# An early-fusion transformer block: its token front as one pipeline, with patches and W laid out ahead and the norms on ScalarE

## What was changed

The host lays the image out by patch column (`patches`), transposes W (`wtokT`) and packs the columns of gain, shift and projection biases (`columns`); the transposes of W and of the biases on TensorE go away. The image arrives as eight patch tiles, each with a semaphore of its own, in between W and the text. VectorE measures a tile when it is there; ScalarE normalises patches and tokens by `Identity` with `scale=rstd` and `bias=-mean*rstd`, and scales W by the gain; the shift passes through W as a matmul with the shift as the stationary side. The norms are taken in 14 groups (`NORMS`), with the text and image tiles interleaved with the embedding, and the image's gain and shift take two passes of `scalar_tensor_tensor` where they took three. The order of instructions on ScalarE and VectorE is written out by hand; TensorE puts two token transposes behind each embedding from the fifth on. Attention and the experts keep their instructions.

```diff
...
+    NORMS = [(0, 1), (1, 2), (2, 3), (3, 5), (5, 6), (8, 13), (6, 8), (0, 4), (13, 18), (0, 4), (4, 6), (4, 6), (6, 8), (6, 8)]
...
-        img = shared_a.rearrange("p (c y x) -> p c y x", c=C, y=PS)
+        img = shared_a.rearrange("p (i n) -> p i n", i=NI)
...
+        nmr = sb("nmr", [P, NT])
...
-            sp.dma_start(wtok[:, :, :], A["L0_tok_W"].rearrange("(m p) f -> p m f", p=P)).then_inc(s_ws, 16)
-            for c in range(C):
-                sp.dma_start(shared_a[:, 2048 * c:2048 * (c + 1)],
-                             A["x"][:, c, :, :].rearrange("b (hh y) x -> b hh (y x)", y=PS)).then_inc(s_img[c], 16)
+            def load_patches(i):
+                sp.dma_start(img[:, i, :], A["patches"][i]).then_inc(s_img[i], 16)
+
+            def load_text(j):
+                sp.dma_start(h[0:tile_rows(NI + j), NI + j, :], A["txt"][:, 8 * j:min(8 * j + 8, TXT), :]).then_inc(s_txt[j // 5], 16)
+
+            load_patches(0)
+            load_patches(1)
+            for k in range(2):
+                f = slice(3 * k, 3 * k + 3)
+                sp.dma_start(wT[:, f, :], A["wtokT"][:, f, :]).then_inc(s_ws[k], 16)
+            for i in range(2, 5):
+                load_patches(i)
             sp.wait_ge(d_h0, 1)
-            for j in range(NT - NI):
-                i = NI + j
-                sp.dma_start(h[0:tile_rows(i), i, :], A["txt"][:, 8 * j:min(8 * j + 8, TXT), :]).then_inc(s_txt, 16)
+            for j in range(5):
+                load_text(j)
+            for i in range(5, NI):
+                load_patches(i)
+            for j in range(5, NT - NI):
+                load_text(j)
...
-            pool.wait_ge(d_xn, NT)
+            pool.wait_ge(a_xn, NT)
...
+            act.dma_start(cols[:, :], A["columns"]).then_inc(s_col, 16)
...
+            def root(k):
                 act.wait_ge(d_ve, k + 1)
+                lo, hi = NORMS[k]
                 nc.scalar.activation(sd[:, lo:hi], ve[:, lo:hi], ACT.Sqrt).then_inc(a_sd, 1)
-            for i in range(NI):
-                if i == 3:
-                    act.wait_ge(d_ve, 3)
-                    nc.scalar.activation(sd[:, NI:NT], ve[:, NI:NT], ACT.Sqrt).then_inc(a_sd, 1)
-                if i == 5:
-                    act.wait_ge(s_wt2, 16 * 5)
-                    nc.scalar.copy(w16[:, 0, :, :, :], wqkv[:, :, :, :]).then_inc(a_w16, 1)
+
+            def patch_norm(k, i):
+                act.wait_ge(d_rs, k + 1)
+                if i >= 2:
+                    act.wait_ge(p_tT, i - 1)
+                nc.scalar.activation(tokn[:, i % 2, :], img[:, i, :], ACT.Identity, bias=nmr[:, i:i + 1],
+                                     scale=rstd[:, i:i + 1]).then_inc(a_tok, 1)
+
+            def keep_tT(i):
                 act.wait_ge(p_tT, i + 1)
                 if i >= 2:
                     act.wait_ge(p_emb, i - 1)
                 nc.scalar.copy(tT[:, i % 2, :], ps[:, 2048 + 1024 * (i % 2):2048 + 1024 * (i % 2) + FC * P]).then_inc(a_tT, 1)
 
+            def token_norm(k, n):
+                i = ORDER[n]
+                act.wait_ge(d_rs, k + 1)
+                if n >= 2:
+                    act.wait_ge(p_xT, n - 1)
+                nc.scalar.activation(xn[:, n % 2, :], h[:, i, :], ACT.Identity, bias=nmr[:, i:i + 1],
+                                     scale=rstd[:, i:i + 1]).then_inc(a_xn, 1)
+
+            def keep_xT(n):
+                i = ORDER[n]
+                act.wait_ge(p_xT, n + 1)
+                for k in range(KD):
+                    last = nc.scalar.copy(flat_tile(xnT[:, 0, :, :], i)[:, k], tile_flat(bank(2 + n % 2, D), i)[:, k])
+                last.then_inc(a_xT, 1)
+
+            root(0)
+            patch_norm(0, 0)
+            root(1)
+            patch_norm(1, 1)
+            keep_tT(0)
+            act.wait_ge(s_col, 16)
+            for f in range(FC):
+                act.wait_ge(s_ws[f // 3], 16)
+                nc.scalar.activation(wTg[:, f, :], wT[:, f, :], ACT.Copy, scale=gain[:, f:f + 1]).then_inc(a_wt, 1)
+            root(2)
+            patch_norm(2, 2)
+            keep_tT(1)
+            root(3)
+            patch_norm(3, 3)
+            keep_tT(2)
+            patch_norm(3, 4)
+            keep_tT(3)
+            root(4)
+            patch_norm(4, 5)
+            keep_tT(4)
+            root(5)
+            token_norm(5, 0)
+            token_norm(5, 1)
...
+            token_norm(8, 7)
+            act.wait_ge(s_wt2, 16 * 5)
+            nc.scalar.copy(w16[:, 0, :, :, :], wqkv[:, :, :, :]).then_inc(a_w16, 1)
...
+            keep_xT(16)
+            keep_xT(17)
...
-            for c in range(C - 1):
-                dve.wait_ge(s_img[c], 16)
-                for i in range(NI):
-                    V.bn_stats(st[:, i, c, :], img[:, c, :, PS * i:PS * (i + 1)])
-            dve.wait_ge(s_img[C - 1], 16)
...
+            def patch_stats(i):
+                dve.wait_ge(s_img[i], 16)
+                for c in range(C):
+                    last = V.bn_stats(st[:, i, c, :], img[:, i, D * c:D * (c + 1)])
+                return last
...
+            def measure(k, stats, parts):
+
+                if stats is not None:
+                    link(stats)
+                lo, hi = NORMS[k]
                 for i in range(lo, hi):
-                    last = V.bn_stats(st[:, i, C - 1, :], img[:, C - 1, :, PS * i:PS * (i + 1)])
+                    last = V.bn_aggr(mv[:, i, :], st[:, i, 0:parts, :].rearrange("p a b -> p (a b)"))
+                link(last)
+                V.tensor_scalar(ve[:, lo:hi], mv[:, lo:hi, 1], EPS, None, ALU.add).then_inc(d_ve, 1)
+
+            def invert(k):
+                dve.wait_ge(a_sd, k + 1)
+                lo, hi = NORMS[k]
+                link(V.reciprocal(rstd[:, lo:hi], sd[:, lo:hi]))
+                V.scalar_tensor_tensor(out=nmr[:, lo:hi], in0=mv[:, lo:hi, 0], scalar=-1.0, in1=rstd[:, lo:hi],
+                                       op0=ALU.mult, op1=ALU.mult).then_inc(d_rs, 1)
+
+            def take_embed(i):
+                dve.wait_ge(p_emb, i + 1)
+                link(V.tensor_tensor(h[:, i, :], bank(i % 2, D), crow, ALU.add))
+                V.bn_stats(st[:, i, 0, :], h[:, i, :]).then_inc(d_emb, 1)
...
+            def gain_and_shift(lo, hi):
...
+                    last = V.scalar_tensor_tensor(out=h[:, i, :], in0=h[:, i, :], scalar=mv[:, i, 0:1], in1=rows[:, G2, :],
+                                                  op0=ALU.subtract, op1=ALU.mult)
                 link(last)
                 for i in range(lo, hi):
-                    last = V.bn_aggr(mv[:, i, :], st[:, i, :, :].rearrange("p a b -> p (a b)"))
-                link(last)
-                V.tensor_scalar(ve[:, lo:hi], mv[:, lo:hi, 1], EPS, None, ALU.add).then_inc(d_ve, 1)
-                dve.wait_ge(a_sd, wait)
-                link(V.reciprocal(rstd[:, lo:hi], sd[:, lo:hi]))
-
-            def patch_norm(i):
-                if i >= 2:
-                    dve.wait_ge(p_tT, i - 1)
-                V.tensor_scalar(tokn[:, i % 2, :].rearrange("p (c y x) -> p c y x", c=C, y=PS),
-                                img[:, :, :, PS * i:PS * (i + 1)],
-                                mv[:, i, 0:1], rstd[:, i:i + 1], ALU.subtract, ALU.mult).then_inc(d_tok, 1)
-
-            def take_embed(i):
-                dve.wait_ge(p_emb, i + 1)
-                link(V.tensor_tensor(h[:, i, :], bank(i % 2, D), crow[:, :], ALU.add))
-                V.bn_stats(st[:, i, 0, :], h[:, i, :]).then_inc(d_emb, 1)
-
-            def norm_begin(lo, hi):
-
+                    last = V.scalar_tensor_tensor(out=h[:, i, :], in0=h[:, i, :], scalar=rstd[:, i:i + 1], in1=rows[:, B2, :],
+                                                  op0=ALU.mult, op1=ALU.add)
+                last.then_inc(d_g, 1)
...
+            def take_xT(n):
+                dve.wait_ge(a_xT, n + 1)
+                i = ORDER[n]
+                for k in range(KD):
+                    last = V.tensor_tensor(flat_tile(xnT[:, 1, :, :], i)[:, k], tile_flat(bank(2 + n % 2, D), i)[:, k],
+                                           flat_tile(xnT[:, 0, :, :], i)[:, k], ALU.subtract)
+                last.then_inc(d_xT, 1)
...
+            measure(0, patch_stats(0), C)
+            invert(0)
+            measure(1, patch_stats(1), C)
+            invert(1)
+            measure(2, patch_stats(2), C)
+            invert(2)
+            patch_stats(3)
+            measure(3, patch_stats(4), C)
             dve.wait_ge(p_cr, 1)
             dve.wait_ge(s_row, 16 * 3)
-            link(V.tensor_tensor(crow[:, :], bank(3, D), rows[:, BTOK, :], ALU.add))
-            dve.wait_ge(s_txt, 16 * (NT - NI))
-            for i in range(NI):
-                if i + 2 < NI:
-                    patch_norm(i + 2)
-                if i == 1:
-                    for j in range(NI, NT):
-                        last = V.bn_stats(st[:, j, 0, :], h[:, j, :])
-                    link(last)
-                    norm_begin(NI, NT)
-                if i == 2:
```

(257 more changed lines are left out.)

133 lines of the change are left out of this document (22 added, 111 removed).

## The program it belongs to

```python
def reference(x, txt, ...):
    # tokens: x (16, 3, 128, 128) in patches of 16x16 -> 64 tokens of 768 values per image
    t = x.reshape(B, C, h, P, w, P).transpose(0, 2, 4, 3, 5, 1).reshape(B, h * w, P * P * C)
    t = einsum('bnp,dp->bnd', layernorm(t, ln1_g, ln1_b), W) + b
    h = concatenate([layernorm(t, ln2_g, ln2_b), txt], axis=1)      # txt (16, 77, 256); h (16, 141, 256)
    # attention: 16 heads of 16, causal
    x = layernorm(h)
    q, k, v = x @ wq + bq, x @ wk + bk, x @ wv + bv
    h = h + softmax(causal(q @ k.T / 4)) @ v @ wp + bp
    # feed-forward: the best 2 of 8 experts for each token, by softmax(X @ Wg + bg)
    X = layernorm(h)
    expert = silu((X @ W1 + b1) * (X @ W3 + b3)) @ W2 + b2
    return h + (weighted sum of the two chosen experts) @ Wf + bf
```

## Where the time went without the edit

| | |
|---|---|
| median of 3 runs | 645.35 us (644.2 to 647.0) |
| the profiled execution | 639.63 us, span 637.7 us |
| busy, share of the span | TensorE 80%, VectorE 66%, ScalarE 50%, GpSimd 43% |
| first projection matmul (line 1258) starts | 98.11 us |
| granted TensorE clock over the span | 0.893 |

### One profiled run, no edit

The page is one execution under the profiler, slowest core; times in us unless marked ns, Lnnn a source line. Parts: engine busy times, 40 slices in busy tenths (PEclk is TensorE's granted clock), DMA queues, the critical chain, the costliest instruction groups (busy, mean ns, idle before and its releaser), DMA issues.

```text
span 637.7 us, 14562 instructions
## 1 busy us (share of the span) xinstructions
PE 508.8 (80%) x5314; PEld 331.7 (52%) x5314; DVE 421.5 (66%) x925; ACT 321.5 (50%) x604; POOL 275.5 (43%) x306
## 2 busy tenths in 40 slices
PE   2397248962898888889779527999999999999878
PEld 1386114541555555556468513566666666666446
DVE  1765974544788888787667794766666666666235
ACT  2031164530778687776822501656566565656243
POOL 9201000016465555544410604888886666664100
PEclk9599558995799989898998658999999999999989
DMA  8800001579376567731210304565556556555194
GB/s 216 219 2 0 1 1 21 209 173 287 94 159 126 127 134 159 136 103 46 71 32 0 133 17 134 165 214 183 208 198 206 197 180 219 184 184 195 60 289 113
DMA packets 48339, 86.02 MB, mean 135 GB/s; under 512 B 6442, under 2 KB 35220, under 8 KB 47892
## 3 DMA queue, kind: packets, MB, share of 16 engines
q0 software_dynamic: 14288, 52.31, 25.4%
q1 hardware_dynamic: 33536, 32.42, 20.5%
q10 hardware_dynamic: 452, 0.40, 0.3%
HBM read 67.59 MB, written 17.38 MB: 133 GB/s over the span
## 4 chain that ended last, share of the span: by engine, by line
PE 52%; ACT 14%; DVE 13%; DMA 10%; SPq 5%; issue 4%; POOL 0%; POOLq 0%; DVEq 0%; ACTq 0%
PE ps L1514 17%; PE ps L1534 9%; ACT arena L694 4%; DMA qk_scratch<-weights 3%; DMA weights<-in_x 3%; PE ps L1524 3%; ACT xn L689 3%; PE ps L1210 2%; PE ps L1444 2%; PE ps L1258 2%; PE ps L1578 2%; DVE shared_c L908 2%; PE ps L1365 2%; PE ps L1506 1%; PE ps L1275 1%
## 5 line engine op out<-in xcount | busy, mean ns | idle before, releaser
L1514 PE MATMUL ps<-weights,shared_c 128*128 x516 | 125.2, 379 | 0.8 <-ACT shared_c L742 0.8
L747 ACT COPY arena<-ps 128x1024 f16<-128x1024 f16 x43 | 43.5, 1012 | 50.9 <-PE ps L1524 50.9
L1514 PEld LDWEIGHTS ps<-weights,shared_c 128*128 128x128 f16 x516 | 47.0, 98 | 41.7 <-issue 1.3
L1534 PE MATMUL ps<-weights,arena 128*128 x516 | 64.5, 274 | 2.4 <-ACT arena L747 2.4
L610 POOL DMA_INDIRECT y_scratch<-shared_c,dst_i x43 | 43.0, 999 | 40.1 <-DVE shared_c L1125 35.0
L1534 PEld LDWEIGHTS ps<-weights,arena 128*128 128x128 f16 x516 | 46.5, 97 | 25.2 <-issue 19.1
L1365 PE MATMUL ps<-identb,onesb 128*128 128x512 bf16 x182 | 57.8, 412 | 0.0
L583 POOL DMA_INDIRECT shared_c<-x_scratch,src_i x43 | 41.2, 959 | 37.0 <-DVE tab L1108 24.5
L595 POOL DMA_INDIRECT arena<-in_b,tab x43 | 47.9, 1115 | 13.1 <-issue 13.1
L689 ACT ACTIVATE xn<-ps,shift 128x512 f32<-128x512 f32 x32 | 22.4, 700 | 58.2 <-PE ps L1275 58.0
L742 ACT COPY shared_c<-ps 128x512 f16<-128x512 f16 x43 | 25.2, 586 | 51.3 <-PE ps L1506 51.3
(11 more groups left out here) (248 smaller groups left out, 1205.4 us busy)
## 6 DMA issues: line engine op xcount, KB each, us to landing
stage<-in_L_ffn_W POOLq DMA_DIRECT2D x24, 256.0 KB, 3.1
weights<-in_L_ffn_W POOLq DMA_DIRECT2D x24, 256.0 KB, 3.7
qk_scratch<-weights SPq DMA_DIRECT2D x8, 564.0 KB
arena<-qk_scratch SPq DMA_DIRECT2D x32, 141.0 KB, 4.8
weights<-in_x SPq DMA_DIRECT2D x3, 1024.0 KB, 15.1
v_scratch<-weights SPq DMA_DIRECT2D x17, 136.0 KB, 4.1
x_scratch<-shared_c SPq DMA_DIRECT2D x3, 768.0 KB, 3.7
arena<-qk_scratch SPq DMA_DIRECT2D x32, 70.5 KB, 5.0
```

Source lines behind the costliest of these rows:

```text
L747: nc.scalar.copy(sT[:, t.z, :, :, :].rearrange("p s m n -> p (s m n)"), bank(2).bitcast(fp16)).then_inc(a_sT, 1)
L1514: last = mm(o, xt[:, z, x, k, :], wres[:, s, bass.ds(e, 1), c:c + HID].rearrange("p e n -> p (e n)"), start=(k + x + s == 0), stop=(k == K ...
L1534: last = mm(o, sT[:, t.z, x, m, :], wres[:, s, bass.ds(e, 1), c:c + D].rearrange("p e n -> p (e n)"), start=(m + x + s == 0), stop=(m == M ...
```

## On the chip

New time over old: 0.9605, so faster.

The kernel after the change takes 619.97 us (median of 4 runs, 617.74 to 622.22) against 645.29 before: a ratio of 0.9605, 95% interval 0.9565 to 0.9646. The profiled execution took 617.74 us with a span of 616.0, where before had 637.7.

A forecast was written before the change was run, and what follows sets the result against it. The prediction took the front before the projections as the bound: VectorE's work ending at 67 us, TensorE's chain near 70, with stalls about 73. That is 25 us earlier, so 645 - 25 = 620 us, range 611 to 631.

The forecast's parts named there:

- What the front saves reaches the end: Attention and experts start from the projections with unchanged instructions, so time saved before the first projection matmul should reach the end whole.
- The pace of the embeddings would hold: TensorE embeds eight patch tiles at 3.25 us each, plus some token transposes and waits, from about 16 to near 48.
- the feared case: Handoffs between ScalarE and VectorE starve TensorE before the projections: clock at half, front 14 us later, 659 us; slower 0.03.
- the starved case: TensorE short of work: embeddings about 5.2 us for 2.59, last norms queued behind, front 14 us later, 659 us; slower 0.03.
- The projections at 73, 25 us earlier: With some stalls in the fixed orders, the first projection matmul starts at about 73 us instead of 98.11.
- its three terms: TensorE before the projections: embeddings start at about 16 us, end near 48, then the remaining work until about 73.
- The tail behind the embeddings: After embeddings end near 48: a last norm chain and four image tiles, low parts 1.29 us each, to near 70.
- the room left for stalls: Allowance for stalls in the engines' fixed orders, moving the projections' start from near 70 to about 73 us.
- The sum 645 - 25 = 620: Whole kernel: time before, 645 us, less 25 us for the earlier projections gives 620 us.
- VectorE's work as the bound behind the first embedding: VectorE before the projections: 47 us of work remaining at about 20 us would end at 67 without a stall.
- some 55 us of work on VectorE: VectorE before the projections: loses about 13 us of norms, gains 7 of short operations, keeps about 55 us.
- VectorE would be held until 20 us by the last row parameters and the shift's product: At the kernel's start VectorE can do only some 8 us of its work until these are there, at about 20 us.

## Afterwards

### Why the prediction was right in the time, and where it was off

**The main cause.** The projections (the first matmuls to queries and keys) start at 77.18 us for 98.11, because the first embedding (the product of the first patch tile with W) starts at 18.05 us for 33.65: that is 15.6 of the 20.9 us, and the stretch behind it is 5.3 us shorter (59.1 for 64.5). With the new kernel made to wait for the whole image, which landed at 24.3 us, the first embedding started at 35.3, the projections at 96.1, and the time was that of before (642.4 us, ratio 0.9989, interval 0.9958 to 1.0019). Early arrival alone does not do it: in the kernel before, with only the image laid out and loaded by patch, the projections started 4.1 us earlier (94.0), since ScalarE took the root of the last six tiles' variance ahead of the first tile's copy. Nor does the rest without the early arrival: with the image awaited as a whole and W's work issued first, they started 5.2 us earlier than before (92.9). Added, these two give 9.3 us; together the parts of the change give 20.9. So tiles that land one by one pay in full only with the rest of the change. That the part of the rest which counts most is the order, in which the first tile's work stands ahead of anything that needs the last, is read from that trace of ScalarE; the order was not changed alone.

**What the front saves reaches the end: right.** The stretch from the first projection to attention's output projection took 226.3 us for 226.5, and the next one 54.8 in both. In the six runs of the experiments the first of these took 229.2 to 231.9 us, for a reason that is not shown, so their times do not follow the start of the projections to the microsecond.

**The pace of the embeddings would hold, and TensorE would not be starved by the handoffs from ScalarE and VectorE: right in the main.** Six of the last seven embeddings take about 2.75 us, and the granted clock between 20 and 50 us is 0.94. A little of the feared case came: TensorE stood idle for 1.49 and 2.00 us until ScalarE's norm and copy came, and the embedding behind the second wait took 4.51 us at a granted clock of 0.63. The eight took 32.2 us from first to last; the forecast had allowed 32. The price given for the starved case, 14 us, does not come out of its own numbers: eight embeddings at 5.2 us for 2.59 are 21 us.

**The projections at 73, 25 us earlier: off by 4 us, the step that failed.** Two of its three terms were short by 2 us each. The first embedding was put at 16 us and came at 18.05, behind the second half of W at 12.7 us and a product of the shift that takes 5.46 us. The forecast had not asked at which clock this product would run. The windows of the product show it; first the kernel after, then the run with the norms on VectorE, then the kernel before with the image by patch:

```profile
12.79:18.25 5.46, 5.46 (x13) 4.38 (x14) 3.55 (x12) 3.16 (x6) 5.24 (x22) 0.50 1.06 304
```

```profile
18.24:21.93 3.69, 3.69 (x14) 3.13 (x14) 2.86 (x9) 1.50 (x4) 3.18 (x12) 0.75 1.04 311
```

```profile
19.73:22.60 2.87, 2.85 (x12) 2.19 (x12) 2.87 (x10) 0.00 (x0) 2.28 (x10) 1.00 1.13 242
```

The granted clock (the number before the last two) was 0.50, 0.75 and 1.00, and the time 5.46, 3.69 and 2.87 us. In the kernel after, TensorE was busy for only 1.75 of the 6.4 us ahead of the product; the twelve products of `ones` by `ident` that the change puts at its start, whose results go nowhere, had ended at 6.35 us. As an estimate from these rows, at the upper level the first embedding would have come near 15.5 us. The tail behind the embeddings was put at 25 us and took 27. It was to hold four image tiles of 1.29 us each; all eight were split there, 9.9 us, and part of that went into the room left for stalls.

The sum 645 - 25 = 620 met the measured 619.97 by luck. The traces show 21.7 us less span, not 25: the traced execution of before took 639.63 us, 5.7 under its median, that of after 617.74, 2.2 under. The kernel before ran at medians of 642.85 and 645.42 us in two later series of 13 runs, so a few microseconds between the medians are scatter. The prediction also set its terms side by side without saying that most of the gain would lie ahead of the first embedding.

**VectorE's work as the bound behind the first embedding: right in kind, though the norms taken off it paid only in part.** The forecast of some 55 us of work on VectorE before the projections was met with 53.8. With eight operations of 0.44 us (3.5 in all) left out of the image's second norm, the stretch behind the first embedding fell by 3.6 us. With all norms put back on VectorE it grew by 3.7 us, though VectorE was then busy there for 8 us more: its waits took up the rest. So the offload to ScalarE is worth 3.7 us there, and another 3.7 ahead of the first embedding for a reason that the prediction did not know (below). The interleaving of the token norms with the embeddings is worth 2.7 us: with stages put back and the norms left on ScalarE, the projections started at 79.9.

**VectorE would be held until 20 us by the last row parameters and the shift's product: right in time, wrong in reason.** VectorE took the product at 19.17 us without having waited for it. The product had ended at 18.25, and the last of the row parameters had landed at about 13 us (issued at 2.2, 11.0 to landing). VectorE had stood idle for 5.43 us until the third patch tile landed at 14.0, and then measured tiles up to the fifth, which landed at 17.6.

What stays open: how much of the 15.6 us is the host's transposed W. In the kernel before, W was transposed and copied out at about 9.6 us, long before the image was there, so the transposes were not on that path. The scaling of W and the product of the shift were: VectorE came to them only behind the first two tiles' norms, and they filled 25.5 to 33.8 us. The new order without the host's transposes was not run. The times of the runs scatter too far to place any of these shares to a microsecond; they rest on one trace each.

### What to carry to other kernels

Look for the first piece of work that the long stretch behind it waits for, and ask on each engine whether an instruction that needs the last piece of data stands ahead of it: loading in pieces paid 4 us with the old order, and the new kernel lost 16 to 19 us when it had to wait for the whole image. A stretch that runs as a chain passes a late start on in full (17 us late gave 19 us late). A forecast that adds up a front should place the first and the last of its steps one by one, and ask at which granted clock the first one runs, since small misses of one sign add up.

### What the runs showed of the hardware

With the norms on VectorE, a `tensor_scalar` over 128x768 fp32 from SBUF to SBUF that takes 0.68 us took 8.04, from 6.10 to 14.14 us, while GpSimd ran four memsets in a row until 13.36. ScalarE's norm of the same tile, in the same stretch of the kernel after, took 1.03 us. VectorE's statistics ran beside the same memsets there at their usual pace: 1.07 us for three from 6.43 us. In the kernel before with the image by patch, even an addition on 128x2 values, at 11.76 us, took 1.98 us for 0.17, while in the kernel after one on 128x1 values took 0.15 at 7.81, beside the same memset. The Trainium skill, "SBUF — State Buffer", section "Who interferes with whom", says that a `tensor_scalar` can, when its operands allow it, take a pair of ports that VectorE shares with GpSimd, that whichever is second then blocks fully, and that ScalarE waits on nobody. The 8.04 and the 1.03 us agree with it; a run without the memset was not made, so the cause is read from the times alone. In the kernel before nothing of this was seen, since its first patch norm came at 24.3 us, behind all of GpSimd's constants. So data that lands early can bring VectorE's norm up against GpSimd's start-up work; with the norms on ScalarE the first embedding came at 18.05 us for 21.76.
